# Three places per unit for side pieces in the expert loops, and linear attention's last pieces in loop 2

### What does this kernel compute?

```python
x = x + 0.5 * _L0_ffn_ref(_layernorm(x), ...)    # token shift, sigmoid gate, squared relu
x = x + _L0_attn_ref(_layernorm(x), ...)         # softmax attention, 16 heads of 8
x = x + 0.5 * _L0_ffn_ref(_layernorm(x), ...)
x = x + 0.5 * _L1_ffn_ref(_layernorm(x), ...)    # routed, 8 experts, 2 per token
x = x + _L1_attn_ref(_layernorm(x), ...)         # linear attention, causal sums, softplus
x = x + 0.5 * _L1_ffn_ref(_layernorm(x), ...)

def _L1_ffn_ref(x, norm_scale, w_router, w_up, w_down):
    xn = rms_norm(x, norm_scale)
    scores_topk, idx = jax.lax.top_k(xn @ w_router.T, TOP_K)
    weights = jax.nn.softmax(scores_topk, axis=-1)
    up = moe_linear(xf, ids, w_up)          # row i gets the weights of expert ids[i]
    u, gate = jnp.split(up, 2, axis=-1)
    down = moe_linear(u * jax.nn.silu(gate), ids, w_down)
    return sum_over_topk(down * weights) + skip
```

### Which lines change?

Loops 0 and 2 get three places per unit for side pieces, the third between the transposes of the hidden values and the down product. Scatters use the first two of them. The last but one group of rounds 1 and 3 is routed by itself in the stage before, so only the last group is left for the loop. The pieces that were left at the end of linear attention become the first side pieces of loop 2. On the loops' side every engine's program gets the same third place, as shown for TensorE.

```diff
-SIDE_BANK = 1
+SIDE_BANK, PLACES = 1, 3
...
@@ -230,10 +230,18 @@
     g = range(part * HALF_GROUPS // 2, (part + 1) * HALF_GROUPS // 2)
     if tiles:
         yield OTHER, ("rroot", r, part * TPB, part * TPB + tiles)
-    yield OTHER, ("rnorm", r, part)
+    yield OTHER, ("rnorm", r, part * TPB, (part + 1) * TPB)
     for i in g:
         yield PRODUCT, ("rext", r, i)
         yield PRODUCT, ("rscore", r, i)
+
+
+def route_group(r, g):
+
+    yield OTHER, ("rroot", r, g * TPG, (g + 1) * TPG)
+    yield OTHER, ("rnorm", r, g * TPG, (g + 1) * TPG)
+    yield PRODUCT, ("rext", r, g)
+    yield PRODUCT, ("rscore", r, g)
 
 
 def route_slots(r):
@@ -312,6 +320,8 @@
             begin.setdefault(n + 1, []).append(routes)
         if ("ms", SIDE_MIXES - 3) in out:
             begin.setdefault(n + 1, []).append(list(route_part(1, 0, TPB)))
+        if ("ms", SIDE_MIXES - 2) in out:
+            begin.setdefault(n + 1, []).append(list(route_group(1, HALF_GROUPS - 2)))
         if scatters and n % 2 == 0:
             out.append(scatters.pop(0))
         if ("rplace", 0) in out:
@@ -328,7 +338,7 @@
     k.a_left = works
     assert [work[0][1] for work in works] == [("div", BATCH - 1, GROUP_PAIRS - 1, HALVES - 1)] and not scatters, (works, scatters)
     order = [piece for out in k.a_plan for piece in out]
-    assert ("ms", SIDE_MIXES - 2) in order
+    assert ("rscore", 1, HALF_GROUPS - 2) in order
     for b in range(1, BATCH):
         assert any(("max", b) in out for out in k.a_plan[:STEPS_PER_BATCH * b])
     for b in range(2, BATCH):
@@ -419,13 +429,15 @@
             routes += list(route_part(2, 0, HALF)) + list(route_part(2, 1, 0)) + list(route_slots(2))
         if ("lstats", HALF_GROUPS + 1) in out:
             routes += list(route_part(3, 0, TPB))
+        if ("lstats", GROUPS - 2) in out:
+            routes += list(route_group(3, HALF_GROUPS - 2))
         if ("rplace", 2) in extra:
             scatters = transfers("scat", 2)
         fill(extra)
         k.l_plan.append((before, state, out, extra))
         k.l_sums.append(sums)
-    k.l_left = [piece for work in works for _, piece in work] + [piece for _, piece in routes] + scatters
-    fill(k.l_left)
+    assert not routes and not scatters
+    k.l_left = works
 
 
 def unit_width(u):
@@ -434,14 +446,15 @@
 
 def plan_loop(k, r):
 
-    slots = [[] for _ in range(2 * (UNITS + 3))]
+    places = [[[] for _ in range(PLACES)] for _ in range(UNITS + 3)]
+    slots = [place for unit in places for place in unit[:2]]
     for g in range(HALF_GROUPS):
         slots[(26 if r % 2 == 0 else 5) + 4 * g].append(("keep", r, g))
     works = []
     if r == 0:
         works = k.a_left
     elif r == 2:
-        works = [list(route_part(3, 1, TPB)) + list(route_slots(3))]
+        works = k.l_left
     else:
         for n, piece in enumerate(transfers("gath", r - 1)):
             slots[n].append(piece)
@@ -457,25 +470,25 @@
         if r == 1:
             k.l_more = sorted(linear_prepare(0), key=lambda one: one[1][0] not in ("lxt", "lz", "lv"))
     scatters = []
+    for n, out in enumerate(place for unit in places for place in unit) if r % 2 == 0 else ():
+        out += turn_of(works, 4)
+        if n % PLACES < 2:
+            out += scatters if n // PLACES == UNITS + 2 and n % PLACES else scatters[:1]
+            scatters = scatters[1:]
+        if ("stats", BATCH - 1, HALVES - 1) in out:
+            works.insert(0, [(OTHER, ("factors", TILES - TPG, TILES))] + list(side_mix(SIDE_MIXES - 1)))
+        if ("ms", SIDE_MIXES - 1) in out or ("lstats", GROUPS - 1) in out:
+            works.append(list(route_group(r + 1, HALF_GROUPS - 1)) + list(route_slots(r + 1)))
+        if ("rplace", r + 1) in out:
+            scatters = transfers("scat", r + 1)
     for n, out in enumerate(slots):
-        if r == 0 or r == 2:
-            out += turn_of(works, 4)
-            out += scatters if n == len(slots) - 1 else scatters[:1]
-            scatters = scatters[1:]
-            if ("stats", BATCH - 1, HALVES - 1) in out:
-                works.insert(0, [(OTHER, ("factors", TILES - TPG, TILES))] + list(side_mix(SIDE_MIXES - 1)))
-            if ("ms", SIDE_MIXES - 1) in out:
-                works.append(list(route_part(1, 1, TPB)) + list(route_slots(1)))
-            if ("rplace", r + 1) in out:
-                scatters = transfers("scat", r + 1)
-        elif r == 1 and ("lnorm", 0) in [piece for one in slots[:n] for piece in one]:
+        if r == 1 and ("lnorm", 0) in [piece for one in slots[:n] for piece in one]:
             if k.l_more[0][1][0] not in ("lexp", "lln") or n >= 2 * (UNITS + 1):
                 out.append(k.l_more.pop(0)[1])
-    assert not works and (r != 2 or ("rweight", 3) in [piece for one in slots for piece in one])
-    plan = [(slots[2 * u], slots[2 * u + 1]) for u in range(UNITS + 3)]
-    k.e_plan[r] = plan
+    assert not works and (r % 2 or ("rweight", r + 1) in [piece for unit in places for one in unit for piece in one])
+    k.e_plan[r] = places
     for u in range(UNITS + 3):
-        first, second = plan[u]
+        first, second, third = places[u]
         if u < UNITS:
             k.banks.fill(("egt", r, u), 0)
         for piece in first:
@@ -489,6 +502,9 @@
                 k.banks.fill(key, SIDE_BANK)
         if 0 <= u - 2 < UNITS:
             k.banks.fill(("eht", r, u - 2), 6)
+        for piece in third:
+            if key := bank_key(piece):
+                k.banks.fill(key, SIDE_BANK)
         if 0 <= u - 3 < UNITS:
             k.banks.fill(("edown", r, u - 3), 7)
 
@@ -1436,7 +1452,7 @@
         elif kind == "rnorm":
             if r >= 2 and piece[2] == 0:
                 V.wait_ge(k.e_scattered[half], 16 * HALF * TOPK * (r // 2))
-            for at in range(piece[2] * TPB, (piece[2] + 1) * TPB):
+            for at in range(piece[2], piece[3]):
                 t = half * HALF + at
                 instruction = V.tensor_scalar(d.xr[:, s, at, :], k.x[:, t, :], k.moments[:, t, 0:1],
                                               d.root[:, 1, at:at + 1], ALU.subtract, ALU.mult)
...
@@ -1687,6 +1703,8 @@
             side(piece)
         if 0 <= u - 2 < UNITS:
             turn_hidden(u - 2)
+        for piece in third:
+            side(piece)
         if 0 <= u - 3 < UNITS:
             down(u - 3)
 
...
@@ -1980,9 +2000,6 @@
             route(piece)
         if n >= L_LAG:
             weighted_sums(n - L_LAG, *L_STEPS[n - L_LAG])
-    for piece in k.l_left:
-        side(piece)
-        route(piece)
 
 
 def dve_linear_side(V, k):
...
```

More of the change, by code:

```diff
@@ L1675, in pe_loop @@
     for u in range(UNITS + 3):
-        first, second = k.e_plan[r][u]
+        first, second, third = k.e_plan[r][u]
         if u < UNITS:
@@ L1728, in dve_loop @@
             hidden(u - 1)
-        for piece in second:
+        for piece in second + third:
             side(piece)
```

### What did one profiled run look like?

The page is one execution under the profiler, slowest core; times in us unless marked ns, Lnnn a source line. Parts: engine busy times, 40 slices in busy tenths (PEclk is TensorE's granted clock), DMA queues, the critical chain, the costliest instruction groups (busy, mean ns, idle before and its releaser), DMA issues.

```text
span 1360.0 us, 20927 instructions
## 1 busy us (share of the span) xinstructions
PE 1083.9 (80%) x7575; PEld 506.8 (37%) x7616; DVE 655.2 (48%) x2066; ACT 807.5 (59%) x1164; POOL 375.9 (28%) x376
## 2 busy tenths in 40 slices
PE   3459889889989999999879499777877677897940
PEld 2332232223222331232256256443444345564630
DVE  5752554464454340433165157467666654633522
ACT  4328778788887899989735255544443332464520
POOL 2100111112100102332002643134330443154535
PEclk9779889999998999999999789789888869998985
DMA  4360450450028301100012233100000001143522
GB/s 137 55 96 1 70 82 1 70 80 3 1 49 145 109 2 62 69 14 28 9 43 82 82 86 92 30 13 19 15 13 1 21 24 40 49 117 93 143 64 68
DMA packets 83411, 74.07 MB, mean 54 GB/s; under 512 B 11248, under 2 KB 77680, under 8 KB 82416
## 3 DMA queue, kind: packets, MB, share of 16 engines
q1 hardware_dynamic: 73824, 55.06, 18.7%
q0 software_dynamic: 8192, 16.79, 4.3%
q10 hardware_dynamic: 1296, 0.86, 0.2%
HBM read 39.26 MB, written 33.42 MB: 53 GB/s over the span
## 4 chain that ended last, share of the span: by engine, by line
PE 52%; DVE 20%; ACT 11%; issue 6%; POOL 3%; DMA 2%; another core or an unknown queue 0%; SPq 0%; POOLq 0%; DVEq 0%; ACTq 0%
PE ps L972 11%; ACT attn_probs L1235 9%; PE ps L1644 9%; PE ps L957 6%; PE ps L1670 4%; PE ps L575 3%; PE ps L866 2%; PE ps L1947 2%; POOL moe_back L1589 2%; PE ps L1656 2%; DVE lin_scores L2076 1%; PE ps L1871 1%; PE ps L1634 1%; PE ps L1960 1%; DVE stats L532 1%
## 5 line engine op out<-in xcount | busy, mean ns | idle before, releaser
L1235 ACT ACTIVATE attn_probs<-ps 128x1024 f32<-128x1024 f32 x512 | 486.2, 1079 | 91.5 <-PE ps L957 91.4
L972 PE MATMUL ps<-attn_probs,attn_v 128*18 128x512 f32 x2048 | 276.1, 612 | 15.9 <-DVE mix_xt L782 10.3
L957 PE MATMUL ps<-stack 50*128 50x512 bf16 x1024 | 168.0, 392 | 16.5 <-DMA stack<-row_maxima 10.3
L1579 POOL DMA_INDIRECT slots<-moe_xr,moe_slot x128 | 125.0, 977 | 192.0 <-ACT attn_probs L1235 78.8
L1589 POOL DMA_INDIRECT moe_back<-results,moe_slot x128 | 123.9, 968 | 117.2 <-PE ps L1634 49.1
L1644 PE MATMUL ps<-stack,lin_scores 128*128 x312 | 154.2, 617 | 0.0
L957 PEld LDWEIGHTS ps<-stack 50*128 50x128 bf16 x1024 | 34.3, 94 | 255.3 <-ACT attn_probs L1235 227.4
L1745 ACT ACTIVATE lin_scores<-ps 128x256 f32<-128x256 f32 x156 | 58.6, 382 | 102.1 <-PE ps L1644 96.3
L1718 DVE TENSOR_TENSOR lin_scores<-ps,lin_scores 128x256 f32<-128x256 f32 x156 | 59.0, 419 | 105.0 <-ACT lin_scores L1745 90.7
L1670 PE MATMUL ps<-stack,lin_scores 128*128 x624 | 86.0, 281 | 12.2 <-issue 6.2
L1670 PEld LDWEIGHTS ps<-stack,lin_scores 128*128 128x128 f32 x624 | 78.0, 196 | 14.3 <-issue 14.3
(11 more groups left out here) (236 smaller groups left out, 1574.5 us busy)
## 6 DMA issues: line engine op xcount, KB each, us to landing
stack<-qk_parts SPq DMA_DIRECT2D x48, 256.0 KB, 8.9
moe_gathered<-slots SPq DMA_DIRECT2D x76, 128.0 KB
results<-lin_heads_out SPq DMA_DIRECT2D x76, 128.0 KB
slots<-zeros SPq DMA_DIRECT2D x2, 2496.0 KB, 15.0
qk_parts<-moe_xr SPq DMA_DIRECT2D x32, 128.0 KB, 4.8
qk_parts<-moe_xr SPq DMA_DIRECT2D x16, 192.0 KB, 2.8
stack<-in_expert_w SPq DMA_DIRECT2D x1, 3072.0 KB
x<-in_x SPq DMA_DIRECT2D x8, 256.0 KB, 8.2
```

Of the source, the lines that this page charges most:

```text
L957: instruction = T.matmul(k.ps[:, SCORE_BANKS[i % 3][s], :], d.stack[b % 2][rows, 1, pair, kt * P:(kt + 1) * P], d.stack[b % 2][rows, 0, pa ...
L972: instruction = T.matmul(k.ps[32 * j:32 * j + STRIP, PV_BANK, :], d.v[:, b % 2, kt, first:first + STRIP], d.probs[:, n % A_PROBS, j * BANK ...
L1235: A.activation(d.probs[:, n % A_PROBS, 2 * e * BANK:2 * (e + 1) * BANK], k.ps[:, banks[0]:banks[1] + 1, :].rearrange("p a n -> p (a n)"), ...
L1579: G.indirect_dma_start(out=k.dram["slots"][half], out_offset=bass.IndirectOffsetOnAxis(ap=d.slot[:, s, at, c:c + 1], axis=0), in_=d.xr[:, ...
```

### How fast was the old version?

| what | before |
|---|---|
| time, median of 3 | 1364.89 us |
| profiled execution, time / span | 1361.96 us / 1360.0 us |
| TensorE (matmuls) busy | 1083.9 us, 80% |
| VectorE busy | 655.2 us, 48% |
| ScalarE busy | 807.5 us, 59% |
| GpSimd busy | 375.9 us, 28% |
| indirect scatters, GpSimd (L1579) | 128, 125.0 us, 977 ns each |
| mean granted TensorE clock | 0.897 |

### Did it help?

Run time stayed within half a per cent, up by 0.35%.

The changed kernel takes 1368.38 us (median of 36 runs, 1357.52 to 1374.68) against 1362.97 us before (36 runs, 1356.98 to 1369.64): 1.0035 times the time before, 95% interval 1.002 to 1.005. It is slower by a third of a per cent, where a gain of 0.8% was forecast.

What follows compares the result with a forecast made beforehand. The prediction took the order of work around two stage borders, not an engine's sum, to bound the kernel where the change touches it. Its terms: 1364.9 - 11.3 - 3 + 3 = 1353.6; predicted 1354 us, range 1346 to 1363.

Steps and rivals of the forecast that it cites:

- Less 1 us for the router group now in the tail of linear attention: End of linear attention: the router group routed there costs 1 us, taken off the 4 us won before loop 2.
- Routing half as many tiles shortens the wait: Start of loop 2: routing half as many tiles shortens the 3.45 us wait before the transposes at 1159.10.
- 3 us in loop 0: Loop 0: closer places make TensorE stand longer for side pieces whose inputs come late, estimated cost 3 us.
- 11.3 us off the path: Border of loops 0 and 1: 9 fewer scatters left for the last slot, 11.3 us off the path.
- 4 us together: Linear attention to loop 2: moving the last pieces and shortening the router transposes' wait win 4 us together.
- The way to the other side that I named: Nearly all 22 pieces before "rplace" in loop 0 and 14 in loop 2 lose 0.6 us each; time about 1372.

Runs made afterwards that it cites:

- the seventh: The changed kernel with side pieces in two places a unit again, sooner routing and moved last pieces kept: 1367.09 us, ratio 1.0046 to the kernel before.

### Why was the prediction wrong?

The kernel became 0.35% slower (interval 0.2% to 0.5%) because the last but one router group of round 3 was routed at the end of linear attention. Done alone in the kernel before, routing this group and its fellow of round 1 sooner gave 1368.8 us against 1361.9 us (1.0041). Taken back alone from the changed kernel it gave 1360.7 us (0.9981). Both runs moved both groups, but only round 3's lengthened its stage: up to loop 0 the sooner routing alone took 671.0 us instead of 670.6, linear attention 307.9 instead of 299.9. In linear attention's last steps it costs 7.9 us: VectorE's 16 small root operations and four normalisations run from 1138.12 to 1142.17, the group's transposes wait 5.12 us for VectorE, and behind them in TensorE's program wait the score products of the last step, which come 10.91 us after the step before instead of 3.92. With round 3's pieces a few steps later, 4.5 of the 7.9 us were gone in the trace; the ratio was 1.0022 (1.0 to 1.0044), which cannot be told from the changed kernel's 1.0035. That routing the group in this tail costs the slowdown is shown by the times; how much of it is program order and how much the pieces themselves rests on one trace of each kernel.

- "Less 1 us for the router group now in the tail of linear attention": this is the step that failed. I counted the pieces as work in a stretch where TensorE idles. They were mainly a wait in program order, and together they cost 7.9 us. Idle time on an engine is no room for a piece whose input comes from another engine, if the critical product stands behind that piece.
- "Routing half as many tiles shortens the wait": it did not. The root chain took 2.9 us for eight tiles (1155.02 to 1157.93) and 2.9 us for four (1138.12 to 1141.06), so the split does it twice, and the wait in loop 2 grew from 3.45 to 4.88 us. Nor could fewer normalisations have helped: before the change the transposes started at 1159.10, when about four of the eight were done; VectorE went on with the rest to 1160.07. The Trainium skill, "VectorE: DVE Perf Modes", in its section on the TRN2 errata, says that such operations pay a fixed cost per instruction that many small tiles pay again and again; by that rule the trace agrees, with 0.17 us for 128x16 and for 128x8 alike.
- "3 us in loop 0" for the closer places was mis-sized: with the third place alone loop 0 grew by 7.6 us, and loop 2, for which I had counted nothing, by 8.1. The side pieces are one long chain through VectorE, TensorE and ScalarE. From loop 0's first transposes to the product that ranks the tokens for their slots it took 54.1 us before and 46.3 after, and part of that gain is the router group taken out of it: with the third place alone it took 50.3 us, and in loop 2 it grew from 21.6 to 24.1. Meanwhile the turns of loop 0 that start beside the chain fell from 12 to 7, and the other turns are still to be done. Over the turns beside the chain the three largest waits grew from 6.7 to 11.6 us, and the granted clock fell from 0.94 to 0.81 in loop 0 and, with the third place alone, from 0.90 to 0.70 in loop 2. After a wait of 3.55 us in loop 0 the granted clock was 0.50, the lower level of 1.2 GHz, from 704.4 to 713.9, and four up products took 3.62 us there; once the chain was over it was 1.00 (722 to 737) and they took 1.88. The Trainium skill, "TensorE: Matmul & The Clock Gate", Part 1, says that the array runs at 2.4 GHz when busy and at half of that when it has not been; the trace agrees with these numbers. How much of the loops' growth is the clock and how much the waits themselves was not separated by a run; in the trace the first 12 turns of loop 0 took 8.9 us longer, of which TensorE was busy for 4.8, with nine matmul records fewer, and idle for 4.1.
- "11.3 us off the path" at the border of loops 0 and 1: the mechanism was right and the last scatter came 11.4 us sooner, counted from loop 0's last transposes. The border itself shrank by 8.3 us, since SyncE issues the next loop's loads behind the last store, which now ends last. The limit could be seen before the change: ScalarE's last copy there ended at 771.3, 7 us ahead of the load at 778.22, so more than that was only to be had if the stores came sooner too. At the border of loops 2 and 3, where all scatters had a place before, 2 to 3 us were won. Net of the longer loops the third place alone came to 1.0006 (0.9986 to 1.0026), nothing.
- "4 us together" for linear attention's last pieces and the shorter wait: right in sum, but partly by luck. The shorter wait did not come, and the 3 us of TensorE work that loop 2 was to pay were not seen there. With the third place, moving them took linear attention from 300.0 to 295.3 us, loop 2 with its border stayed at 92 us, and the ratio went from 1.0006 to 0.9981 (intervals 0.9986 to 1.0026 and 0.9963 to 1.0, which overlap). With two places the move was not seen in the time: 1.0041 without it and 1.0046 with it, although the last steps up to loop 2 took 19.3 us instead of 24.7.

So the forecast of 1353.6 us was 14.8 us too low against 1368.4. By the stages of the two profiled executions 4.1 us came from loop 0 (7.1 longer, not 3), 3.0 from the border behind it (8.3 shorter, not 11.3) and 11.1 from linear attention, loop 2 and its border together (8.1 longer, not 3 shorter), where the router group's 7.9 us and the third place's cost in loop 2 stand against the moved pieces; the other stages gave 0.5 back. Of these 17.7 us, 1.9 go off since the median before is now 1363.0 us and not 1364.9, and 1.0 since the medians differ by 5.4 us and the profiled executions by 6.4. The way to the other side that I named, closer places that eat the gain, did happen; it ate the gain of the scatters, and the loss came from elsewhere.

### What carries over to other kernels?

A piece put into another engine's idle time is priced by what stands behind it in program order: look which critical product follows it, and how long its inputs take on the other engine, before counting its own work. If side work is a dependent chain that crosses engines, more places per unit need not shorten it (here 54.1 to 50.3 us in one loop, 21.6 to 24.1 in the other); they leave fewer units running beside it, and TensorE waits more and runs at a lower clock meanwhile. When one of several things that end together at a border is shortened, look up when the others end, here the last stores, and take only the difference.

### What did the runs show of the hardware?

The clock carries a wait further than its own length. Between the last two steps of linear attention the changed kernel takes 7.0 us more than the kernel before: 5.3 us is the stand before the group's transposes (5.12 of it counted as their wait), 1.05 us the four transposes, and 0.65 us that the products between them and the scores took longer. The score products then took 2.09 us instead of 1.14, another 0.95 us; the granted clock was 0.50 from 1142.2 to 1147.0 and 1.00 over these products before the change. The distance repeated to 0.1 us: 10.9 us between the last two steps in the changed kernel and with the sooner routing alone, 10.8 us in the changed kernel with two places, 3.9 us in the kernel before and in each kernel where the group was elsewhere.

Against that, an earlier stretch of linear attention differed by 7 us between profiles in which its program was the same: a step of 13.1 us and one of 7.3 in six of the seven kernels, 8.8 and 4.4 in the seventh. In the seventh the granted clock was 0.84 and 1.00 in the two steps, in the changed kernel 0.50 in both. So one profile's total is a poor measure of a change of 5 us.
